# A four-layer decoder on eight cores: the unit norm moved from GpSimd's pow to Ln and Exp on ScalarE, table loads ahead of waits, and another order of all engines' work

## The chip, the cores and the metric

The kernel runs on all 8 cores of one Trainium2 chip, as the same program on each. Every core decodes two batches of the sixteen and exchanges nothing with the others. The metric is the device time of one execution in microseconds (us), taken on the slowest core. Each core has five engines, and each engine works through its own list of instructions in order: TensorE (PE; its weight loads are PEld), VectorE (DVE), ScalarE (ACT), GpSimd (POOL) and SyncE (SP), which issues the DMAs. An engine that waits for a semaphore holds up everything behind that wait in its own list.

## The reference, cut to what matters

The input is `x` (16 x 128 tokens x 128), a context of the same shape and a mask. Four layers follow one another; each has a self-attention, a cross-attention or its like, and a feed-forward part, and each part is added to `x`:

- layer 0: attention with rotary positions, retention with the context, and a feed-forward net whose weights are butterfly products (nine stages up, nine down) with a Gelu;
- layer 1: a Fourier filter whose coefficients depend on a "fractal dimension" of the first batch's first tokens after layer 0, with an error-correcting code on top; masked cross-attention; a mixture of eight linear experts;
- layer 2: attention with relative positions; relu attention; a mixture with an attention of its own;
- layer 3: a "geodesic" attention; a single-head attention; a mixture of eight two-layer nets.

The part that the change touches is in the geodesic attention. Queries and keys of each of the 16 heads (8 numbers each) are scaled to length one, and the weights come from the angle between them:

```
q, k = q / |q|, k / |k|
c = clip(q . k, -1 + 1e-7, 1 - 1e-7)
weight = (1 + arccos(...)) ** (-power), normalised over columns and rows
```

So one number per token and head, 1/|q| or 1/|k|, is needed: 32 numbers for each of the 128 tokens.

## The kernel before, in words

**Lanes.** A core works on three streams. Lanes 0 and 1 are its own two batches, 128 tokens each. Lane 2, the head lane, is the first 8 tokens of batch 0, which every core takes through layer 0 for itself, as the fractal dimension depends on them. For each engine the steps of a lane are written as a generator (`all_layers`, and `layers_1_to_3` in it), in classes `TensorStages`, `VectorStages`, `ScalarStages` and `PoolStages`. Further generators carry work that belongs to no lane: the butterfly matrices (`up_stages`, `down_stages`, with `up_copies` on ACT and `down_copies` and `up_cross` on DVE), the fractal dimension (`fractal`), the relative-position table, the lifted weights, bias rows in parts (`bias_rows_in_parts`, DVE), and fillers: 110 matmuls on PE that nobody reads.

**The order.** `interleave` takes the next step of the generator whose digit comes next in the string `ORDER[engine]`. 0, 1 and 2 are the lanes; the digits above are the other generators in the order in which the engine's block lists them (for PE: 3 up stages, 4 down stages, 5 position table, 6 fractal, 7 lifted weights, 8 fillers). The five strings are the schedule.

**Feed-forward of layer 0.** PE multiplies the weights by seven stages for up and seven for down, and each stage needs the copy of the one before (up by ACT, down by DVE). DVE then does two more up stages (`up_cross`), PE transposes the result, ACT copies it, and only then can a lane multiply with it (L554), take Gelu on ACT (`gelu`, L1305) and multiply back (L562). When the head lane has added its result (L939), the chain of the fractal dimension begins, which ends in the filter matrix `circ`.

**Attention.** For four groups of four heads, PE makes scores (L457), DVE takes the maximum and subtracts it (`shift_scores`, L904 and L905), PE transposes (L466), ACT takes Exp (L1284), PE multiplies with the values (L484), ACT copies, PE transposes back, and DVE normalises (L919, L920). The relative attention of layer 2 also writes its position scores to DRAM and reads them back skewed (L1720, L1732), and PE adds them (L448).

**The geodesic attention of a lane.** PE projects queries, keys and values (L673). ACT squares the first two (`unit_squares`, L1325) and copies the values. DVE sums the squares by head (L1043) and bounds them below (L1044). POOL raises the 32 sums to the power -1/2 (`unit_norms`, L1518). DVE makes one Newton step (`unit_apply`, L1052 to L1055) and scales the rows (L1062). PE transposes them (L679), ACT copies them (L1330), DVE spreads the keys (L885), PE makes the cosines (L476), DVE clips them (L1069). Then ACT has its long part, which it does for whole halves of 1024 columns: two Ln for each half (`cosine_logs`, L1345 and L1347), Tanh and Arctan (`angles`, L1355 and L1360), Ln and Exp again (`kernel_values`, L1368 and L1372). DVE sums the columns (L1088), PE multiplies with the values, DVE normalises (L1106 to L1109), and ACT copies the transposed result (`take_attT`, L1298).

**ACT's tables.** `use_tables` loads a set of functions by hand when another is needed: EXP_LN for Ln and Exp, one for Tanh and Arctan, one for Gelu, one for Sin. In `exponentials`, `gelu`, `gates`, `cosine_logs` and `single_exp` it stands behind the wait for the data. `angles` and `kernel_values` have it first already.

Of the kernel before, what the change touches and what calls it, by code (L numbers as in the profile page):

```python
# [18 lines left out]
ALU = mybir.AluOpType  # L19
# [34 lines left out]
SCALES = (2, 4, 8, 16, 32)  # L54
LANE_RANGE = range(LANES)
# [7 lines left out]
        "1230143330112401220051100101011001100110011001100",  # L63
    "sync":
        "11211000001",
    "tensor":
        "111111011111011021014311311313000012000000210434134320022222220120222222727242023420104202512071"
        "081678067077816011171080180708808110111111881018110180010100001118010088101000010101080118801880"
        "880110111110811018888088088808800000888088888808888811881111118111111111810000000010010101108011"
        "000110111111801008000088888188180010800000088111180801011001111001801018108110000081801008111011"  # L70
        "088800000800118188888188888101881810180881880108088180180101818801801110101001010100110000010000"
        "000110118888",
    "vector":
        "121102201108811111111008151800000000321218155121111512222222244422452022024225220020500000606277"
        "117777777107170777777717770101011110101000000111111110000101000111111101101111110101011011111010"
        "000000000000000110001100000111111111111110000000011111111000000111110100001000110000010110100111"
        "111101000010110101111111111110000000011001111000100011000101100100000010010101111011111000001110"
        "100110000111010010111110011111000000000000001011100000000111101",
    "scalar":
        "101111213313300100033322122220235012201550115445041015000555110110111100001010101011111011000000"  # L80
        "001111111001010001111100100001101010100011110010000111010101010001011110110010011011001100001100"
        "00100101",
# [35 lines left out]
def decoder_program(nc, dram, cols, out):  # L118

    with ExitStack() as whole:  # L120
# [47 lines left out]
        rows_copied = lane_sems("rows_copied")  # L168
# [655 lines left out]
        class VectorStages:  # L824
# [403 lines left out]
        class ScalarStages:  # L1228
# [51 lines left out]
            def exponentials(self, u, g, n=SEQ):  # L1280

                self.wait(shifted_psum[u])
                use_tables(EXP_LN)
                nc.scalar.activation(group_heads(sx[u], g, n), group_heads(core, g, n), ACT.Exp, scale=HSCALE)\  # L1284
                    .then_inc(probs_ready[u], 1)
# [27 lines left out]
            def gates(self, u):  # L1313
                self.wait(gate_max[u])
                use_tables(EXP_LN)
                nc.scalar.activation(gate[u][:, 48:56], gate[u][:, 8:16], ACT.Exp, bias=gate[u][:, 24:25])\
                    .then_inc(gate_exp[u], 1)
# [22 lines left out]
            def cosine_logs(self, u, half):  # L1340

                self.wait(scores_taken[u], GROUPS // 2)
                use_tables(EXP_LN)
# [41 lines left out]
            def single_exp(self, u):  # L1385
                self.wait(scores_taken[u])
                use_tables(EXP_LN)
# [107 lines left out]
        class PoolStages:  # L1495
# [13 lines left out]
            def norm(self, u, n=SEQ):  # L1509
# [66 lines left out]
        with nc.Block() as block:  # L1576
# [24 lines left out]
            def _(pool):  # L1601
# [13 lines left out]
                def lane(u):  # L1615
# [19 lines left out]
                    yield p.unit_norms(u)  # L1635
# [605 lines left out]
```

## Time and profile before

| | |
|---|---|
| median of 3 runs | 302.92 us (302.39 to 303.04) |
| the profiled execution's own time | 300.9 us |
| its span on the slowest core | 299.1 us |
| spans of the eight cores | 295.8 to 299.1 us |
| busy: PE, DVE, ACT, POOL | 249.5, 170.0, 115.1, 50.3 us |

Busy time of PE holds the fillers and counts pipelined matmuls one over the other. The span starts with the first instruction on the core and ends with its last; the execution's own time has 1.8 us more around it. A row of a timeline gives the start in us from the span's start, the busy time, engine, line, operation, tile written and tiles read, shapes, the count of instructions that were merged, and in brackets how long the engine was idle before and what ended that. The granted clock of PE is given as a share of 2.4 GHz: 1.00 is 2.4 GHz and 0.50 is 1.2 GHz.

### The profile page before, as it was taken

How to read it: one execution, taken by the hardware profiler on the slowest of the kernel's cores; microseconds unless marked ns; L12 is line 12 of the kernel's file. 1: busy time of each engine (PE TensorE's matmuls, PEld its weight loads, DVE VectorE, ACT ScalarE, POOL GpSimd, SP SyncE). 2: the span in 40 equal slices, each digit the busy share in tenths (PEclk: the TensorE clock that was granted, in tenths of full speed). 3: DMA queues.
4: the chain of work that ended last, by engine and by line, in shares of the span. 5: the costliest groups of instructions: out<-in, count | busy, mean ns of one | idle time of the engine just before them, and what ended most of it. 6: DMA issues, size and time to landing. Idle time of an engine off the chain costs nothing.

```text
span 299.1 us, 4562 instructions; the slowest of 8 cores (295.8 to 299.1 us)
## 1 busy us (share of the span) xinstructions
PE 249.5 (83%) x1770; PEld 173.8 (58%) x1770; DVE 170.0 (57%) x495; ACT 115.1 (38%) x246; POOL 50.3 (17%) x72
## 2 busy tenths in 40 slices
PE   6659899998899988999999997992831549899996
PEld 6347597675456654466446674561310138789996
DVE  2492578778356568811748777982652646543113
ACT  1113143348513142340214443330385997334230
POOL 4762020032210002010101112007035000100000
PEclk9787989999996999889999999998555556999999
DMA  6999950000000000269640000000000000000000
GB/s 184 308 346 339 334 208 5 0 1 3 0 1 2 0 2 0 45 173 256 143 88 2 1 2 0 2 1 0 0 0 1 2 0 0 2 0 2 0 2 18
DMA packets 11319, 18.52 MB, mean 62 GB/s; under 512 B 561, under 2 KB 9793, under 8 KB 10657
## 3 DMA queue, kind: packets, MB, share of 16 engines
q1 hardware_dynamic: 11298, 18.23, 20.7%
q8 instruction: 14, 0.23, 0.3%
q14 instruction: 7, 0.06, 0.1%
HBM read 14.95 MB, written 3.28 MB: 61 GB/s over the span
## 4 chain that ended last, share of the span: by engine, by line
PE 57%; DVE 18%; ACT 12%; POOL 5%; DMA 3%; issue 2%; SPq 1%; DVEq 0%; ACTq 0%
PE core L457 6%; PE own L1755 6%; PE core L466 5%; PE own L638 5%; PE core L626 5%; POOL hs L1518 4%; PE own L484 4%; DVE pT L905 4%; DVE hs L904 3%; DMA bias_rest<-in_biases 3%; PE core L431 3%; ACT L1492 3%; PE core L1768 3%; PE core L448 2%; PE core L1775 2%
## 5 line engine op out<-in xcount | busy, mean ns | idle before, releaser
L1755 PEld LDWEIGHTS own<-first 128*128 128x128 f32 x220 | 34.8, 220 | 15.1 <-issue 14.8
L1755 PE MATMUL own<-first 128*128 128x128 f32 x220 | 42.3, 318 | 0.0
L1512 POOL TENSOR_TENSOR rs<-mv,minus_half 128x1 f32<-128x1 f32 (+1 forms) x27 | 15.0, 557 | 155.9 <-DVE mv L842 155.9
L904 DVE TENSOR_REDUCE hs<-core 128x4 f32<-128x512 f32 (+1 forms) x44 | 27.9, 635 | 14.5 <-PE core L457 14.3
L466 PE MATMUL core<-first,pT 128*128 128x128 f32 x160 | 28.0, 312 | 5.8 <-DVE pT L905 5.8
L1284 ACT ACTIVATE sx<-core 128x512 f32<-128x512 f32 (+1 forms) x44 | 24.0, 560 | 20.4 <-PE core L466 19.0
L905 DVE TENSOR_TENSOR pT<-core,hs 128x512 f32<-128x512 f32 (+1 forms) x44 | 28.3, 644 | 1.2
L466 PEld LDWEIGHTS core<-first,pT 128*128 128x128 f32 x160 | 21.4, 162 | 11.2 <-DVE pT L905 9.8
L484 PE MATMUL own<-sx,v 128*32 128x128 f32 (+1 forms) x416 | 20.1, 281 | 5.4 <-DVE v L1096 5.4
L1239 ACT COPY xnT<-own 128x128 f32<-128x128 f32 (+1 forms) x24 | 6.2, 257 | 41.6 <-PE own L365 41.6
L1006 DVE SCALAR_TENSOR_TENSOR x_all<-own,gate,x_all 128x128 f32<-128x128 f32 x32 | 11.2, 349 | 18.5 <-PE own L638 17.7
L457 PE MATMUL core<-kX,qk 32*128 32x512 f32 (+1 forms) x88 | 21.5, 613 | 0.0
L484 PEld LDWEIGHTS own<-sx,v 128*32 128x32 f32 (+1 forms) x416 | 13.9, 113 | 12.7 <-DVE v L1096 7.4
L1525 POOL TENSOR_TENSOR kX<-qk,first 128x512 f32<-128x512 f32 x10 | 10.8, 1078 | 47.5 <-ACT qk L1251 43.4
L626 PE MATMUL core<-xnT,later 128*128 128x128 f32 x128 | 16.7, 276 | 0.0
L626 PEld LDWEIGHTS core<-xnT,later 128*128 128x128 f32 x128 | 15.4, 192 | 0.1
L848 DVE TENSOR_SCALAR xn<-x_all,mv,rs 128x128 f32<-128x128 f32 (+2 forms) x27 | 10.0, 369 | 7.8 <-POOL rs L1512 7.3
L679 PE MATMUL own<-first,pT 128*128 128x128 f32 x4 | 1.4, 448 | 14.8 <-DVE pT L1062 14.8
L1518 POOL TENSOR_TENSOR hs<-hs,minus_half 128x32 f32<-128x32 f32 x2 | 11.8, 5884 | 7.7 <-DVE hs L1044 7.7
L365 PE MATMUL own<-first,xn 128*128 128x128 f32 (+1 forms) x24 | 7.7, 322 | 5.9 <-DVE xn L848 4.0
L1492 ACT ACT_TABLE_LOAD x9 | 11.5, 1283 | 1.5 <-PEq L2227 0.7
L431 PE MATMUL core<-rel,qvT 32*128 32x512 f32 x32 | 11.3, 625 | 0.5 <-DVE sx L912 0.4
(266 smaller groups left out, 441.3 us busy)
## 6 DMA issues: line engine op xcount, KB each, us to landing
later<-in_later SPq DMA_DIRECT2D x1, 2404.5 KB, 21.4
later<-in_later SPq DMA_DIRECT2D x1, 2244.0 KB, 27.5
stages<-in_stages SPq DMA_DIRECT2D x2, 1024.0 KB, 13.4
later<-in_later SPq DMA_DIRECT2D x1, 2048.0 KB, 32.7
sx<-shift SPq DMA_DIRECT2D x8, 256.0 KB, 5.3
shift<-sx SPq DMA_DIRECT2D x4, 384.0 KB, 5.6
shift<-pT SPq DMA_DIRECT2D x4, 384.0 KB, 4.8
stages<-in_stages SPq DMA_DIRECT2D x2, 512.0 KB, 9.5
```

Of the source, the lines that this page charges most:

```text
L431: nc.tensor.matmul(bank(b), qvT[u][group_rows(g), later:later + SEQ], head_positions(later)[group_rows(g), :], start=True, stop=True)\
L457: nc.tensor.matmul(by_head(out, PER_GROUP), qk[u][group_rows(g), 0:n], masked_keys(u)[group_rows(g)], start=mask is None, stop=True).then_ ...
L466: last = nc.tensor.transpose(out, rows, ident)
L484: last = nc.tensor.matmul(own[u][rows:rows + 32, t * 128:t * 128 + n], v32[u][0:n, pair, 2 * b:2 * b + 2, :], sx[u][0:n, h * 128:h * 128 + ...
L626: last = nc.tensor.matmul(plane(bank(2 * u + e % 2), c), field("L3_ffn_W1")[:, a:a + 128], xnT[u][:, :], start=True, stop=True)
L904: yield from self.after(nc.vector.tensor_reduce(m, s, AX, ALU.max))
L905: nc.vector.tensor_tensor(group_heads(summed[u], g, n), s, per_head(m, n), ALU.subtract)\
L1284: nc.scalar.activation(group_heads(sx[u], g, n), group_heads(core, g, n), ACT.Exp, scale=HSCALE)\
L1492: nc.scalar.preload_act_table_set(name)
L1512: nc.gpsimd.tensor_tensor(rs[u][0:n, 1:2], mv[u][0:n, 1:2], minus_half[0:n, :], ALU.pow).then_inc(rstd_ready[u], 1)
L1518: nc.gpsimd.tensor_tensor(hs[u][:, 2 * HEADS:4 * HEADS], hs[u][:, 0:2 * HEADS], minus_half[:, :].to_broadcast([SEQ, 2 * HEADS]), ALU.pow). ...
L1755: nc.tensor.matmul(filler_out[:, 0:128], ident, ident, start=True, stop=True)
```

## The change

1. `unit_norms` is a step of ACT now, not of POOL: Ln of 2^30 times the sum of squares, and Exp of -1/2 times that, on 128 x 32 numbers, with a wait of ACT for its own Ln between the two. It makes sure of the EXP_LN set ahead of the wait for the sums. What comes out is the reciprocal norm divided by 2^15. DVE's Newton step takes 2^30 into its first constant, and the scaling of the rows (L1062) multiplies by 2^15 as well, as a `scalar_tensor_tensor` in place of a `tensor_tensor`. The Newton step stays.
2. The semaphore `rows_copied` goes, and DVE's wait for it: ACT copies the values ahead of its Ln, in its own list.
3. In `exponentials`, `gelu`, `gates`, `cosine_logs` and `single_exp`, `use_tables` moves ahead of the wait.
4. All five strings of `ORDER` are new. POOL has 47 steps for 49, ACT 202 for 200; PE has 492, DVE 447 and SP 11 as before. What moves in them, as far as the prediction speaks of it:
   - PE, layer 0: before, up stages 0 to 3 and down stage 0 stand between lane 1's transposed scores and lane 0's scores, and the other stages between lane 0's attention and the head lane's. Now all scores and weighted values of lanes 1, 0 and 2 come first, and up stage 0 follows the head lane's last weighted values. Of the three lanes' multiplications with the butterfly matrix the head lane's stands first, where lane 1's did.
   - DVE, layer 0: the first two steps of `bias_rows_in_parts` stood ahead of lane 1's `shift_scores`; now the first one stands behind lane 0's and the others later still.
   - PE, masked attention of layer 1: before, lane 0's mask and score products stand among lane 1's transposes and weighted values. Now lane 1's transposes and weighted values come together, with two mask products and lane 0's queries in between, and lane 0's scores follow lane 1's transpose back.
   - DVE, the same place: lane 1's `normalise` stood behind lane 0's first two groups of `shift_scores`; now it follows lane 1's own four groups.
   - DVE, lane 1's `unit_apply`: two of lane 0's `add_expert` steps stood ahead of it, now one does; three stand between it and `mask_keys`, and four between that and the first clip.
   - ACT, geodesic: lane 0's `unit_norms` stands directly behind its `unit_squares` and ahead of lane 1's `angles`; lane 0's `take_unit_rows` stands between lane 1's `angles` and `kernel_values`, as before.
   - PE, behind lane 1's geodesic values: 9 fillers stand between its transpose back and its output product, for 10 before.
   - SP: lane 1's result is stored ahead of lane 0's.

```diff
+LN_SHIFT = 2.0 ** 30
...
     "gpsimd":
-        "1230143330112401220051100101011001100110011001100",
+        "12031103033120210244510101011000111001100101010",
     "sync":
-        "11211000001",
+        "11211000010",
...
-                yield from self.after(nc.vector.scalar_tensor_tensor(out=t, in0=n2, scalar=-0.5, in1=r,
+                yield from self.after(nc.vector.scalar_tensor_tensor(out=t, in0=n2, scalar=-0.5 * LN_SHIFT, in1=r,
...
-                self.wait(rows_copied[u])
-                nc.vector.tensor_tensor(rows(tok[u][:, 0:256]), rows(own[u][:, 0:256]), per_head(r, HDIM), ALU.mult)\
+                nc.vector.scalar_tensor_tensor(out=rows(tok[u][:, 0:256]), in0=rows(own[u][:, 0:256]),
+                                               scalar=LN_SHIFT ** 0.5, in1=per_head(r, HDIM), op0=ALU.mult, op1=ALU.mult)\
                     .then_inc(qk_ready[u], 1)
...
             def gelu(self, u, n):
+                use_tables(GELU)
                 self.act.wait_ge(up_ready, 1)
                 self.wait(h_psum[u])
-                use_tables(GELU)
...
-                nc.scalar.copy(value_slots(u)[:, :, :, 0:HDIM], in_pairs(own[u][:, 256:384])).then_inc(rows_copied[u], 1)
+                nc.scalar.copy(value_slots(u)[:, :, :, 0:HDIM], in_pairs(own[u][:, 256:384]))
+
+            def unit_norms(self, u):
+                self.seen.next(var_ready[u], 7)
+                use_tables(EXP_LN)
+                self.wait(var_ready[u])
+                n2, r = hs[u][:, 0:2 * HEADS], hs[u][:, 2 * HEADS:4 * HEADS]
+                self.link(nc.scalar.activation(r, n2, ACT.Ln, scale=LN_SHIFT))
+                nc.scalar.activation(r, r, ACT.Exp, scale=-0.5).then_inc(rstd_ready[u], 1)
+                self.seen.next(var_ready[u], 2)
...
             def geodesic_attention(self, u):
                 yield self.norm(u)
                 yield self.unit_squares(u)
+                yield self.unit_norms(u)
                 yield self.take_unit_rows(u)
...
-            def unit_norms(self, u):
-
-                self.wait(var_ready[u])
-                nc.gpsimd.tensor_tensor(hs[u][:, 2 * HEADS:4 * HEADS], hs[u][:, 0:2 * HEADS],
-                                        minus_half[:, :].to_broadcast([SEQ, 2 * HEADS]), ALU.pow).then_inc(rstd_ready[u], 1)
-                self.seen.next(rstd_ready[u])
```

## Rows read from the trace of the kernel before

**Rows 1.** The page's first line, and its chain that ended last, by engine.

```profile
span 299.1 us, 4562 instructions; the slowest of 8 cores (295.8 to 299.1 us)
...
PE 57%; DVE 18%; ACT 12%; POOL 5%; DMA 3%; issue 2%; SPq 1%; DVEq 0%; ACTq 0%
```

**Rows 2.** Two lines of the kernel: shortest/median/longest in ns, first and last start.

```profile
L1518 POOL TENSOR_TENSOR hs<-hs,minus_half x2: 5433/5884/6336, 202.9 to 222.0; 128x32 f32<-128x32 f32 x2
...
L1492 ACT ACT_TABLE_LOAD  x9: 1283/1283/1283, 0.7 to 246.2; - x9
```

**Rows 3.** DVE's timeline, lane 1's unit norm up to the first two clips.

```profile
202.63 0.18 DVE L1044 TENSOR_SCALAR hs<-hs 128x32 f32<-128x32 f32 x1
...
208.43 0.19 DVE L1052 SCALAR_TENSOR_TENSOR hs<-hs 128x32 f32<-128x32 f32 x1 [4.84 <-POOL hs L1518]
...
211.33 1.12 DVE L1006 SCALAR_TENSOR_TENSOR x_all<-core,gate,x_all 128x128 f32<-128x128 f32 x3
213.57 1.29 DVE L1069 TENSOR_SCALAR sx<-core 128x512 f32<-128x512 f32 x2 [1.13 <-PE core L476]
```

**Rows 4.** ACT's timeline, from lane 0's squares to lane 1's last copy.

```profile
220.86 0.36 ACT L1325 ACTIVATE pT<-own 128x256 f32<-128x256 f32 x1
...
230.30 0.37 ACT L1330 COPY qk<-own 128x256 f32<-128x256 f32 x1 [3.71 <-PE own L679]
...
251.63 0.25 ACT L1298 COPY attT<-own 128x128 f32<-128x128 f32 x1
```

**Rows 5.** Stretches: length, PE, PEld, DVE, ACT, POOL busy (instructions), granted clock, DMA.

```profile
204.00:206.00 2.00, 0.00 (x0) 0.00 (x0) 0.00 (x0) 0.00 (x0) 2.00 (x1) 1.00 0.00 0
...
208.00:210.00 2.00, 0.41 (x2) 0.29 (x2) 1.43 (x6) 0.00 (x0) 0.32 (x1) 0.50 0.00 0
...
251.00:253.00 2.00, 1.44 (x22) 0.79 (x21) 1.88 (x8) 0.88 (x3) 0.00 (x0) 0.81 0.00 0
```

**Rows 6.** ACT's and DVE's timelines: operations like the added ones.

```profile
72.46 0.21 ACT L1991 ACTIVATE fractal_tile<-fractal_tile 128x5 f32<-128x5 f32 x1 [0.56 <-DVE fractal_tile L1935]
...
198.15 0.29 DVE L934 TENSOR_TENSOR x_all<-x_all,own 128x128 f32<-128x128 f32 x1
...
259.13 0.35 DVE L1124 SCALAR_TENSOR_TENSOR x_all<-own,hs,x_all 128x128 f32<-128x128 f32 x1
```

**Rows 7.** The chain that ended last, in layer 0: start, us, what.

```profile
13.91 1.65 DVE bias_bf L1865
...
25.89 1.26 PE core L1768 x8
...
33.09 0.60 ACT w_up L1980
...
58.35 0.91 PE own L554 x8
...
59.32 1.28 ACT L1492
...
65.54 0.29 DVE x_all L939
```

**Rows 8.** DVE's timeline, masked attention of layer 1.

```profile
100.43 0.69 DVE L904 TENSOR_REDUCE hs<-core 128x4 f32<-128x512 f32 x1 [6.11 <-PE core L457]
...
103.28 0.26 DVE L919 RECIPROCAL hs<-own 128x16 f32<-128x16 f32 x1
```

**Rows 9.** SP's and PE's timelines, relative attention: lane 1's positions come back.

```profile
132.82 2.63 SPq L1732 DMA_DIRECT2D sx<-shift  x4
...
140.39 1.88 PE L448 MATMUL core<-sx,first 128*128 128x512 f32 x4
```

**Rows 10.** PE's timeline (fillers), the chain (one pass), the page's groups (all passes).

```profile
246.69 2.34 PE L1755 MATMUL own<-first 128*128 128x128 f32 x10
...
262.86 0.89 PE core L626 x8
...
L626 PE MATMUL core<-xnT,later 128*128 128x128 f32 x128 | 16.7, 276 | 0.0
```

More of the change, by code:

```diff
@@ L62 @@
     "gpsimd":
-        "1230143330112401220051100101011001100110011001100",
+        "12031103033120210244510101011000111001100101010",
     "sync":
-        "11211000001",
+        "11211000010",
     "tensor":
-        "111111011111011021014311311313000012000000210434134320022222220120222222727242023420104202512071"
-        "081678067077816011171080180708808110111111881018110180010100001118010088101000010101080118801880"
-        "880110111110811018888088088808800000888088888808888811881111118111111111810000000010010101108011"
@@ L70 @@
-        "000110111111801008000088888188180010800000088111180801011001111001801018108110000081801008111011"
-        "088800000800118188888188888101881810180881880108088180180101818801801110101001010100110000010000"
-        "000110118888",
-    "vector":
[L74 to L78, printed above, removed]
+        "102111110112111110110000000010121101012210000202222102222222223403023432023432434712047342152011"
@@ new lines @@
+        "061078067771086888101011071770110111111118100818010111110010000181880811011000000810818008888810"
+        "100011111011018888080888808888000000808888888181111111111811111188818000000100010010110011000180"
+        "811111110100008800181010800000088011118888001088100111100110110810101008001018008180811180100808"
+        "800800118188818888881188001018881080101888088101801181010111110101010010100000101001100000108888"
+        "088888888888",
+    "vector":
+        "022110120110011111111200000001120821112222222280108850002520801201212051202220251244544535462776"
+        "717707717700170777717777107771011111101000000111111111100111010010110101111111111100111110001000"
+        "000000000000001100101000000111111111111101000000011111110100000111110100001000110000010110001111"
+        "110101010010110101111111111100001000011011110001000011000101100000100000011011101111111000001010"
+        "101000011000111101101011111111000000000110001100000001111000010",
@@ L79 @@
     "scalar":
-        "101111213313300100033322122220235012201550115445041015000555110110111100001010101011111011000000"
-        "001111111001010001111100100001101010100011110010000111010101010001011110110010011011001100001100"
-        "00100101",
+        "102111110010010022222302333233321505321014011500455410105551510101111111000001010101111011000000"
+        "001111111010010001111100100000110101000111101001000111101010010100010110110110010101110101001100"
+        "1000100100",
 }
@@ L167, in decoder_program @@
         early_values = lane_sems("early_values")
-        rows_copied = lane_sems("rows_copied")
         expanded = lane_sems("expanded")
@@ L1280, in exponentials @@
             def exponentials(self, u, g, n=SEQ):
+                use_tables(EXP_LN)
                 self.wait(shifted_psum[u])
-                use_tables(EXP_LN)
                 nc.scalar.activation(group_heads(sx[u], g, n), group_heads(core, g, n), ACT.Exp, scale=HSCALE)\
@@ L1313, in gates @@
             def gates(self, u):
+                use_tables(EXP_LN)
                 self.wait(gate_max[u])
-                use_tables(EXP_LN)
                 nc.scalar.activation(gate[u][:, 48:56], gate[u][:, 8:16], ACT.Exp, bias=gate[u][:, 24:25])\
@@ L1325, in unit_squares @@
                 nc.scalar.activation(squares[u], own[u][:, 0:256], ACT.Square).then_inc(h_ready[u], 1)
-                nc.scalar.copy(value_slots(u)[:, :, :, 0:HDIM], in_pairs(own[u][:, 256:384])).then_inc(rows_copied[u], 1)
+                nc.scalar.copy(value_slots(u)[:, :, :, 0:HDIM], in_pairs(own[u][:, 256:384]))
+            def unit_norms(self, u):
+                self.seen.next(var_ready[u], 7)
+                use_tables(EXP_LN)
+                self.wait(var_ready[u])
[3 more added lines that the diff above has]
+                self.seen.next(var_ready[u], 2)
             def take_unit_rows(self, u):
@@ L1340, in cosine_logs @@
             def cosine_logs(self, u, half):
+                use_tables(EXP_LN)
                 self.wait(scores_taken[u], GROUPS // 2)
-                use_tables(EXP_LN)
                 c, below = self.halves(sx[u])[half], self.halves(pT[u])[half]
@@ L1385, in single_exp @@
             def single_exp(self, u):
+                use_tables(EXP_LN)
                 self.wait(scores_taken[u])
-                use_tables(EXP_LN)
                 nc.scalar.activation(sx[u][:, 0:128], own[u][:, 0:128], ACT.Exp, scale=DIM ** -0.5,
@@ L1634, in lane @@
                     yield p.norm(u)
-                    yield p.unit_norms(u)
+                    p.seen.next(var_ready[u])
+                    p.seen.next(rstd_ready[u])
                     yield p.norm(u)
```

## The prediction, made before the changed kernel was run

> **What bounds the kernel now.** I read the page first: its span and the chain of work that ended last. No engine fills the span. The chain passes from engine to engine, over half of it through PE, and POOL has 5% of it [rows 1]. That is much for an engine that does so little, so the list of POOL's instructions by line came next. Two of them, the two unit norms, take 5.43 and 6.34 us [rows 2]; both are in the chain, and no other engine covers the first. Then I read the timelines of DVE and ACT around them. The reader is to see two different things there. Lane 1's pow is a plain hole: DVE ends the sums at 202.81, fills 0.74 us with lane 0's work, idles for 4.84, and goes on with the Newton step at 208.43 [rows 3]. Lane 0's pow is not: ACT has lane 1's angles to do meanwhile and idles for only 3.71 before it copies lane 0's rows [rows 4]. From lane 0's squares at 220.86 to lane 1's last copy at 251.63 ACT bounds the kernel, and the rest waits for it. Third, the table of stretches with the granted clock: in the hole PE has nothing to do, and its clock, 1.00 at 204 to 206, is 0.50 at 208 to 210 and comes back only at 251 to 253 [rows 5].
>
> **The sum is made against the profiled execution's own time,** 300.9 us, which is 2.0 below the median of the runs, 302.92. The result is moved up by those 2.0 at the end.
>
> *Lane 1's norm.* Removed: 5.62 us from the end of the sums to the Newton step [rows 3], of which the pow is 5.43 [rows 2], so that two handovers cost 0.19. Added: Ln and Exp on 128 x 32 numbers, and three handovers, about 0.28. The trace has a Ln on 128 x 5 at 0.21 [rows 6] and an ACT copy of 128 x 256 at 0.37 [rows 4]. I take 0.23 each, as 32 columns are nearest to 5. That makes 0.74, with ends at 0.70 and 1.02. Gain 4.9 (4.6 to 4.9). The EXP_LN set is loaded at that point, as Exp ran last, so that no load is added; nine loads in all stay nine [rows 2]. By the Trainium skill (ScalarE: Activation LUTs, "Table sets: the hidden batching unit") exp and ln stand together in one set of that name; were it otherwise, the pair would need two more loads of 1.28 each in each lane. The scaling of the rows changes its form: on 128 x 128 the two forms took 0.29 and 0.35 [rows 6], so I charge 0.1 at twice the width. The removed wait for the values' copy was over long before; nothing comes of it.
>
> *Lane 1's rows to the first Ln.* Before, 208.43 to 214.86 (213.57 and 1.29), 6.4 us, with DVE idle for 1.13 at the end of it while PE makes cosines at 1.2 GHz [rows 3, 5]. Without the hole the clock should stay at 1.00 here and the cosines take half as long. By the Trainium skill (TensorE: Matmul & The Clock Gate, "What's actually happening") PE's clock follows how busy PE has been of late, and the rows fall as that says. But then DVE is the limit, as the new order gives it seven of lane 0's expert steps (0.37 each by the 1.12 for three [rows 3]) ahead of the clips: Newton step and scaling 1.1, three steps 1.1, keys 0.7, four steps 1.5, two clips 1.3, together 5.7. Gain 0.7 (0 to 1.1). Lane 0's next norm runs through PE, DVE and ACT between the halves of lane 1's logarithms, and the clock helps there too: 1.0 (0 to 1.4). So lane 0's squares come 4.9 - 0.1 + 0.7 + 1.0 = 6.5 us earlier.
>
> *Lane 0's norm.* From its squares on ACT is full. The idle 3.71 goes [rows 4]. Instead ACT waits for DVE's sums ahead of the angles, about 0.8, and does Ln and Exp, 0.46 and 0.09 for the link between them. Lane 0's rows are then ready while ACT does lane 1's angles. Gain 3.7 - 1.3 = 2.4. The ends are 0 (the rows are late again, since DVE has lane 1's second logarithm difference between them) and 3.7. The geodesic part thus gives 8.9, and not the 10.3 that two pows less two times 0.74 would make: most of the second pow was covered.
>
> *The table loads.* The hoist acts where a load stands behind a wait. Only Gelu's does: PE's product takes 0.91 from 58.35 on, and then comes 1.28 of load, all on the chain [rows 7]. In the new list it runs beside that product, so at most 0.9 is gained; angles and kernel values had it first already. Hidden otherwise, and free if the cover is gone, as ACT idles there.
>
> *The order in layer 0.* Two things get shorter. The bias casts stood ahead of lane 1's first group, the first for 1.65 [rows 7] and a second much like it; they go behind other work, 3.3 at most. And the head lane's product comes first: from lane 1's product at 58.35 to the head lane's result at 65.54 are 7.2 us, and a product (0.91), a short Gelu, a product back and handovers are some 3 of them, so up to 4 goes, the 0.9 of the load among it. One thing gets later: four up stages ran from 25.89 to 33.69 [rows 7], and now start behind all three lanes' attention. In the worst case these 7.8 us come back in full, less the 4 of the head lane: a loss of 3.8. In the best case 7.3 are gained. I take 3, above the middle, since lane 0's attention, which stood behind those stages, comes forward by as much.
>
> *The order in layer 1.* DVE ends lane 1's four groups at 94.32, idles 6.11 and reaches lane 1's normalise at 103.28, behind lane 0's groups [rows 8]. Between the two lane 1 needs five steps (transpose, Exp, values, copy, transpose back), none above the 0.69 of DVE's own step, some 3 us. So it can be 6 earlier, and with it all that lane 1 does until its positions are written. Their return is issued at 132.82, and PE takes them at 140.39 [rows 9]; that trip moves along. Lane 0's groups are queued behind lane 1's on DVE and PE, and if lane 0 turns into the late one nothing is left. I take 4 (0 to 6).
>
> *Elsewhere* (140 to 200 us, the last nets) the lists hardly differ: 0, and 1 either way. The 9 fillers for 10 ahead of lane 1's output cost PE nothing directly. SP's swapped stores cost nothing, as each waits for its own lane. POOL loses two instructions, and nobody waits for it instead.
>
> Sum: 8.9 + 3 + 4 = 15.9 us off 300.9, which is 285.0, and with the 2.0 up to the median **287.0 us**.
>
> **The rivals.**
>
> *The order gives nothing.* Lane 0 or the stages take back in layers 0 and 1 what lane 1 gains. For it: PE is in 57% of the chain [rows 1], and its list is as long as before. Against it: the hole of 6.11 on DVE is a matter of order alone [rows 8]. Only the 8.9 are left: 300.9 - 8.9 + 2.0 = 294.0.
>
> *The order gives its full ends.* 7.3 and 6 with 8.9 is 22.2: 280.7. For it: both are on one chain, one behind the other. Against it: the moved stages.
>
> *The hole is filled by other waits.* Lane 0's expert steps ahead of lane 1's keys and the two new waits of ACT eat the geodesic part down to the idle times that are sure to go, 4.84 less 0.74, and the order loses the 3.8 of its worst case: about 0.3 is left, and 302.6 is no change.
>
> *Slower: the clock does not come back for the last nets.* The last stage is 32 passes of 8 matmuls (16 of L626 for the hidden layer, by the 128 of its row, and as many for the product back). A pass takes 0.89 at 2.4 GHz, while ten fillers at 1.2 GHz take 2.34, which makes 1.87 for 8 [rows 10]: 1.0 more a pass. Before, the clock rises at about 251.4 after a stretch of fillers [rows 5], and there are fewer of them now. From 16 passes at 1.2 GHz on the gain is gone; 20 passes give 287.0 + 20 = 307. Against it: the passes themselves keep PE busy without a break. The page of the clock named above has activity release the throttle, which speaks against it as well.
>
> **How the numbers follow.** Chances: my forecast 0.52, the order gives nothing 0.25, its full ends 0.15, filled by other waits 0.04, the clock 0.04. About 0.2% is what a measurement of this kernel can tell from no change. Faster by more: the first three, and half of the fourth, 0.94. Within 0.2%: the other half of the fourth, 0.02. Slower: 0.04. The likeliest case alone has 283 to 291, from the ends of the order terms that I took. The range 280 to 295 takes in the two neighbours; about 0.15 is left outside, the slow case and the edges of the fast one among it.
>
> **What would show it.** Right: no POOL instruction above 1.1 us behind layer 0; a Ln and an Exp of about 0.23 on ACT behind each lane's squares, and the Newton step 0.7 to 1.0 behind the sums; clock 1.00 during lane 1's cosines; ACT with no idle above 1 us from lane 0's squares to its last Exp, and 28 to 29 us from those squares to lane 1's copy, where there were 30.8; nine table loads, Gelu's beside PE's product. In layer 0 the head lane's result before 65.54 by about 3; in layer 1 lane 1's normalise some 4 us behind its last group, for 9. The forecast is wrong if lane 1's positions come back later than 133 or 134 us, or if ACT waits for lane 0's rows again.

## The result, and the profile after

The changed kernel takes **280.76 us** (median of 4 runs, 280.45 to 281.87), the kernel before 302.98 on the same chip: a ratio of 0.9275, 95% interval 0.9246 to 0.9305. The forecast was 287.0, in a range of 280 to 295. So the sign and the range held, but the time lies below the 283 to 291 of the likeliest case alone, and on the 280.7 of the rival in which the order gives its full ends. The profiled execution took 280.87, of which the span is 279.1; the one of before took 300.9, which is 2.1 below this median. 20.0 of the 22.2 can therefore be looked for in the two traces.

The page's first line and its chain that ended last, by engine, to be held against [rows 1]:

```profile
span 279.1 us, 4562 instructions; the slowest of 8 cores (276.3 to 279.1 us)
...
PE 53%; DVE 25%; ACT 14%; issue 3%; DMA 3%; POOL 2%; SPq 0%; DVEq 0%
```

POOL's 5% have become 2%. Next the chain through the geodesic attention (start, us, what), where [rows 3, 4] were read before:

```profile
192.29 0.39 ACT pT L1325
...
193.16 0.19 DVE hs L1044
193.37 0.24 ACT hs L1333
193.64 0.24 ACT hs L1334
193.97 0.20 DVE hs L1052
...
199.36 1.16 ACT pT L1354
...
204.15 0.28 ACT pT L1325
...
205.38 0.23 ACT hs L1334
205.62 1.28 ACT L1502
...
210.81 0.26 ACT qk L1339
...
232.13 0.16 ACT attT L1298
```

The reader is to see three things. From the end of lane 1's sums to its Newton step (L1052) it is 0.63, where it was 5.62. From lane 1's squares to lane 0's (both L1325; ACT's timeline starts them at 192.29 and 204.05) it is 11.8, where it was 19.1 (201.76 to 220.86). And from lane 1's first Ln (L1354) on the chain never leaves ACT for more than lane 0's sums, until lane 1's last copy (L1298, 232.04 in the timeline): 28.0 from lane 0's squares to that copy, for 30.8. Together 10.1 are gained between lane 1's squares and lane 1's copy. Nine table loads are in the trace as before, so the pair of Ln and Exp brought none. This agrees with the Trainium skill (ScalarE: Activation LUTs, "Table sets: the hidden batching unit"), by which exp and ln stand together in one set.

The stretches of this part, where [rows 5] had a clock of 0.50 from 208 on (length, then PE, PEld, DVE, ACT and POOL busy with their instructions, then the granted clock):

```profile
198.00:200.00 2.00, 1.37 (x6) 0.42 (x6) 1.93 (x6) 0.64 (x1) 0.00 (x0) 0.95 0.00 0
200.00:204.00 4.00, 2.41 (x5) 1.35 (x5) 2.86 (x6) 3.94 (x5) 0.55 (x1) 0.50 0.00 0
...
232.00:236.00 4.00, 3.47 (x47) 2.51 (x47) 2.78 (x14) 1.44 (x6) 0.55 (x1) 1.00 0.00 0
```

PE is still at 2.4 GHz when it makes lane 1's cosines and falls to 1.2 only when they are done. On this core it is back at 2.4 ahead of the last nets. On cores 0, 1 and 3 it comes back later; on core 0, lane 1's copy is at 227.99, and behind it stands

```profile
230.00:232.00 2.00, 2.00 (x29) 1.74 (x32) 0.78 (x6) 0.38 (x2) 0.55 (x1) 0.50 0.00 0
```

From that copy to the end these three cores take 48.3, the other five 47.05, and all eight took 47.4 to 47.5 before.

In front of all this stand 9.5 more: lane 1's squares start at 192.29, for 201.76. ACT's timeline at the end of layer 0, for [rows 7], where the load stood behind the product at 59.32:

```profile
57.45 1.28 ACT L1502 ACT_TABLE_LOAD   x1
58.86 0.74 ACT L1309 ACTIVATE pT<-own,up_bias 128x8 f32<-128x8 f32 x4
```

And DVE's timeline in masked attention, for [rows 8], where the normalise came 9 us behind lane 1's last group:

```profile
88.36 0.69 DVE L905 TENSOR_TENSOR pT<-core,hs 128x512 f32<-128x512 f32 x1
92.03 0.26 DVE L919 RECIPROCAL hs<-own 128x16 f32<-128x16 f32 x1 [2.98 <-PE own L511]
```

The head lane's result is at 61.26 (65.54 before), lane 1's normalise at 92.03 (103.28), and the positions' return is issued at 122.85 (132.82 in [rows 9]).

These are the slowest cores of the two traces, and core 2 of the kernel before is not like its seven others in masked attention. Its hole of 6.11 [rows 8] is 3.1 on each of them. Here is the end of the same hole on core 0, and then the stretch from 94 to 96 on core 0 and on core 2:

```profile
97.02 0.69 DVE L904 TENSOR_REDUCE hs<-core 128x4 f32<-128x512 f32 x1 [3.10 <-PE core L457]
...
94.00:96.00 2.00, 2.00 (x19) 1.16 (x20) 0.00 (x0) 0.82 (x2) 0.00 (x0) 1.00 0.00 0
...
94.00:96.00 2.00, 2.00 (x11) 2.00 (x10) 0.33 (x1) 1.42 (x3) 0.00 (x0) 0.50 0.00 0
```

So some 3 of the 6.11 came with the clock of that one core. In the median of the eight cores, lane 1's first masked group starts at 88.7 before and 81.6 after, its positions' return is issued at 129.5 and 121.3, and its squares start at 200.5 and 190.0. Of these 10.5, 7.1 are gained up to masked attention, 1.1 from there to the return, and 2.3 behind it.

All runs follow. "Median core" is the median of the eight spans in the profiled execution; the time is that of the slowest core, and the two can move apart. Executions in which the cores of one die ran longer at a lower clock are left out of the times (two of the four of old_masked, which has no ratio), and old_rest, whose profiled execution was one, has the median of cores 0 to 3 in the last column.

| run | median us | ratio to before, 95% interval | median core |
|---|---|---|---|
| before (profiled) | 302.98 | 1 | 297.8 |
| changed kernel | 280.76 | 0.9275 (0.9246 to 0.9305) | 277.2 |
| after_again | 280.37 | 0.9228 (0.9186 to 0.9271) | 276.1 |
| pow_both | 291.09 | 0.9581 (0.9530 to 0.9633) | 286.8 |
| pow_lane1 | 286.55 | 0.9411 (0.9350 to 0.9473) | 283.3 |
| pow_lane0 | 286.41 | 0.9423 (0.9364 to 0.9482) | 280.7 |
| pow_lane0_moved | 283.36 | 0.9363 (0.9323 to 0.9404) | 278.8 |
| pow_lane1_fillers | 289.98 | 0.9552 (0.9502 to 0.9602) | 286.6 |
| lnexp_old_lists | 293.71 | 0.9654 (0.9589 to 0.9719) | 289.8 |
| old_until_codes | 288.51 | 0.9508 (0.9474 to 0.9543) | 282.8 |
| old_masked | 286.05 | none | 280.2 |
| old_rest | 283.85 | 0.9342 (0.9310 to 0.9374) | 278.9 |
| tables_late | 280.19 | 0.9266 (0.9230 to 0.9303) | 277.2 |
| bias_early | 283.22 | 0.9344 (0.9310 to 0.9378) | 279.7 |

### The profile page after: what moved, and what is told of

It is laid out like the page before. It is cut to its first block, busy times and chain, and to the rows that moved or that the text cites. A ratio compares the mean times of both kernels' runs of the same rounds, so it can differ in the third digit from the quotient of the medians.

```text
span 279.1 us, 4562 instructions; the slowest of 8 cores (276.3 to 279.1 us)
## 1 busy us (share of the span) xinstructions
PE 240.4 (86%) x1770; PEld 171.4 (61%) x1770; DVE 164.4 (59%) x495; ACT 115.9 (42%) x250; POOL 36.9 (13%) x70
## 3 DMA queue, kind: packets, MB, share of 16 engines
q1 hardware_dynamic: 11298, 18.23, 22.2%
## 4 chain that ended last, share of the span: by engine, by line
PE 53%; DVE 25%; ACT 14%; issue 3%; DMA 3%; POOL 2%; SPq 0%; DVEq 0%
PE own L1759 6%; PE own L638 5%; PE core L626 5%; PE core L457 5%; DVE hs L904 5%; DVE pT L905 4%; PE own L484 4%; DVE x_all L1006 4%; PE core L466 3%; PE core L1772 3%; PE core L448 3%; DMA first<-in_first 3%; PE core L1779 2%; PE core L431 2%; ACT L1502 2%
## 5 line engine op out<-in xcount | busy, mean ns | idle before, releaser
L1759 PE MATMUL own<-first 128*128 128x128 f32 x220 | 40.2, 315 | 0.0
L466 PE MATMUL core<-first,pT 128*128 128x128 f32 x160 | 25.1, 290 | 2.8 <-DVE pT L905 2.7
L466 PEld LDWEIGHTS core<-first,pT 128*128 128x128 f32 x160 | 19.1, 149 | 8.9 <-DVE pT L905 5.5
L484 PE MATMUL own<-sx,v 128*32 128x128 f32 (+1 forms) x416 | 18.9, 281 | 6.0 <-DVE v L1096 5.9
L484 PEld LDWEIGHTS own<-sx,v 128*32 128x32 f32 (+1 forms) x416 | 13.3, 112 | 11.8 <-DVE v L1096 8.3
L457 PE MATMUL core<-kX,qk 32*128 32x512 f32 (+1 forms) x88 | 19.4, 598 | 0.4 <-POOL kX L1528 0.2
L1528 POOL TENSOR_TENSOR kX<-qk,first 128x512 f32<-128x512 f32 x10 | 10.3, 1039 | 40.4 <-ACT qk L1251 37.8
L365 PEld LDWEIGHTS own<-first,xn 128*128 128x128 f32 (+1 forms) x24 | 3.4, 147 | 16.4 <-DVE xn L848 9.8
L848 DVE TENSOR_SCALAR xn<-x_all,mv,rs 128x128 f32<-128x128 f32 (+2 forms) x27 | 9.0, 335 | 5.7 <-POOL rs L1522 5.4
L1502 ACT ACT_TABLE_LOAD x9 | 11.5, 1283 | 0.9 <-PEq L2231 0.7
L431 PE MATMUL core<-rel,qvT 32*128 32x512 f32 x32 | 10.2, 626 | 0.1
L841 DVE BATCH_NORM_STATS2 stats<-x_all 128x6 f32<-128x128 f32 (+1 forms) x27 | 7.4, 284 | 4.4 <-DMA x_all<-in_head_x 3.8
## 6 DMA issues: line engine op xcount, KB each, us to landing
later<-in_later SPq DMA_DIRECT2D x1, 2404.5 KB, 21.7
```

The source lines that it names most:

```text
L431: nc.tensor.matmul(bank(b), qvT[u][group_rows(g), later:later + SEQ], head_positions(later)[group_rows(g), :], start=True, stop=True)\
L457: nc.tensor.matmul(by_head(out, PER_GROUP), qk[u][group_rows(g), 0:n], masked_keys(u)[group_rows(g)], start=mask is None, stop=True).then_ ...
L466: last = nc.tensor.transpose(out, rows, ident)
L484: last = nc.tensor.matmul(own[u][rows:rows + 32, t * 128:t * 128 + n], v32[u][0:n, pair, 2 * b:2 * b + 2, :], sx[u][0:n, h * 128:h * 128 + ...
L1502: nc.scalar.preload_act_table_set(name)
L1759: nc.tensor.matmul(filler_out[:, 0:128], ident, ident, start=True, stop=True)
```

## The experiments

**First pair: the norms and the lists, one without the other.** Theory A: the gain is a sum of stretches on one chain. Rival B: the new lists carry it, and would have covered the pows.

pow_both, the changed kernel with the pows back:

```diff
-                yield self.unit_norms(u)
+                if u not in POW_LANES:
+                    yield self.unit_norms(u)
...
+                    if u in POW_LANES:
+                        yield p.unit_norms(u)
```

> The changed kernel, its lists and its table loads, but the unit norm of both lanes by pow on POOL again (the ACT step leaves its list, the POOL step comes back behind the norm before it). Theory A, the gain is a sum of stretches on one chain and the norms are about 10 of it: 280.8 + 9 to 10 = 290 to 291; two pows of 5.4 to 6.3, the clock at 1.2 GHz during lane 1's cosines. Rival B, the new lists would have covered most of the pows, and it is they that carry the gain: 286 or less.

lnexp_old_lists, the changed kernel in the lists of before, with ACT's norm step put right behind the squares of its lane and POOL's two pow steps taken out (of the five lists two are shown):

```diff
     "gpsimd":
-        "12031103033120210244510101011000111001100101010",
+        "12301433301124012200511001010110011001100101100",
     "sync":
-        "11211000010",
+        "11211000001",
...
```

> The changed kernel's steps and table loads in the lists of the kernel before, the norm's ACT step right behind the squares of its lane. Theory A, the norms give the same in either order: 302.9 - 9 to 10 = 293 to 294, which is also what the rival of the prediction in which the order gives nothing stood for (294.0). Rival B, the lists are needed for it: 298 or more.

Measured 291.09 and 293.71, both as theory A has it. By the ratios the norms take 0.0346 off in the old lists and 0.0306 to 0.0353 in the new ones, 9.3 to 10.7 us of 303; the lists take 0.0419 off with the pows and 0.0379 to 0.0426 without, 11.5 to 12.9 us. Within these ranges the two parts add up, and the larger one is the order, for which the forecast had 7. The norms' part in the old lists holds the table loads' new place too, which gave nothing measurable by itself (tables_late below).

The traces tell more finely how far they add. From lane 1's squares to lane 1's copy it is 49.9 on every core of the kernel before, 40.9 in the median of the cores in lnexp_old_lists, 50.8 on every core of pow_both and 39.7 in the changed kernel. So in this stretch the norms give 9.0 in the old lists and 11.1 in the new ones; the order takes 0.9 there with pow and gives 1.2 with Ln and Exp.

**Second pair: one lane's pow at a time.** The same edit with POW_LANES = (1,) and (0,).

> The changed kernel with pow for lane 1 alone; lane 0 keeps Ln and Exp. Theory A: 5.6 from lane 1's sums to its Newton step again, the clock falls in that hole, lane 0's squares come 5 to 7.3 later and all of it reaches the end: 286 to 288. Rival B, DVE's and PE's other work fills the hole: 283 or less.

> The changed kernel with pow for lane 0 alone; lane 1 keeps Ln and Exp. Theory A, ACT has lane 1's angles to do beside that pow, so most of it is covered: 2.4 to 2.8 more, 283.2 to 283.6, with ACT idle by 3 to 4 ahead of lane 0's rows. Rival: nothing covers it, and the pow less Ln and Exp comes on top in full: 5.7 more, 286.5.

pow_lane1 came as expected: 286.55, and 18.2 from lane 1's squares (192.07) to lane 0's (210.24). pow_lane0 missed: 286.41 is the rival's number, and 32.6 from lane 0's squares (203.64) to the copy (236.28) are 4.7 more than in the changed kernel, not 2.4 to 2.8. It is the same 4.7 on all eight cores. The rest of the 6 is not the pow's: on this core the clock is 0.50 until 240, and the way from the copy to the end is 48.4, for 47.05 where the clock is back in time. That the time agrees with the rival's 5.7 is thus chance. DVE's timeline of pow_lane0 shows where the 4.7 come from:

```profile
204.49 0.18 DVE L1046 TENSOR_SCALAR hs<-hs 128x32 f32<-128x32 f32 x1
210.29 0.19 DVE L1054 SCALAR_TENSOR_TENSOR hs<-hs 128x32 f32<-128x32 f32 x1 [5.62 <-POOL hs L1536]
...
210.85 1.22 DVE L1082 TENSOR_TENSOR pT<-pT,sx 128x1024 f32<-128x1024 f32 x1
```

L1082 at 210.85 is lane 1's second logarithm difference. In the new list of DVE it is queued behind lane 0's Newton step (L1054), which waits for the pow; lane 1's angles wait for L1082. In the list of before it stood ahead of them. So the next run moved that one step, in DVE's list:

```diff
     "vector":
...
-        "110101010010110101111111111100001000011011110001000011000101100000100000011011101111111000001010"
+        "110101010010110101111111111100001000011011110001000011000101100100000000011011101111111000001010"
```

> As pow_lane0, with one step of DVE moved: lane 1's second logarithm difference goes ahead of lane 0's Newton step, as in the kernel before. Theory C, formed on pow_lane0: its 4.7 between lane 0's squares and lane 1's last copy are not the pow itself but the step queued behind it on DVE, on which lane 1's angles wait. Then 2.4 to 2.8 of the 4.7 stay (30.4 to 30.8 from the squares to the copy, for 32.6), ACT waits ahead of lane 0's rows and no longer ahead of the angles, and the time falls by about 2 against pow_lane0. Rival, the pow's length counts wherever the step stands: no change within 0.7.

283.36: 3.1 less by the medians, 1.8 by the ratios. The chain of pow_lane0_moved goes through the pow to lane 0's rows and no longer through L1082:

```profile
203.79 0.28 ACT pT L1332
...
204.80 6.35 POOL hs L1536
...
211.26 0.20 DVE hs L1054
...
213.14 0.37 ACT qk L1346
...
234.57 0.16 ACT attT L1305
```

In ACT's timeline this is 30.8 from squares (203.69) to copy (234.48), as expected: 1.8 less than pow_lane0, with a pow that even took 6.35 and not 5.43. It is 30.8 on all eight cores, for 32.6 on all eight of pow_lane0. Another 1.4 lie behind the copy, where the slowest core takes 47.05 here. Theory C holds: of the pow's 4.7, 1.9 belong to the step queued behind its user, and 2.8 stay.

**The clock's part.** In pow_lane1 the clock falls in the hole. The next run keeps PE busy there, with 42 digits 8 ahead of lane 1's transposes:

```diff
-FIRST_FILLERS, FILLERS = 50, 110
+FIRST_FILLERS, FILLERS = 50, 152
...
-        "811111110100008800181010800000088011118888001088100111100110110810101008001018008180811180100808"
+        "811111110100008800181010800000088011118888001088100111100110110810101008001018008888888888888888"
+        "888888888888888888888888888180811180100808800800118188818888881188001018881080101888088101801181"
...
```

> As pow_lane1, with 42 more filler matmuls on PE in the hole of lane 1's pow, ahead of the transposes of its rows; nothing waits for them. Forecast and theory A: the clock stays at 1.00 during lane 1's cosines, and from lane 1's squares to lane 0's it takes 16.6 (1.7 less than the 18.3 of pow_lane1; the changed kernel has 11.8), as the clock's part of the gain was put at 0.7 and 1.0. Rival D, DVE is the limit there in any case and the clock gives nothing: 18.0 to 18.3. Rival E, the clock is most of it and the pow's own wait is partly filled: 15 or less.

The run was slower, 289.98, because a filler step is two matmuls of 0.11 and I had counted it as one. PE's timeline of pow_lane1_fillers:

```profile
193.53 9.76 PE L1777 MATMUL own<-first 128*128 128x128 f32 x86
203.13 0.38 PE L681 MATMUL own<-first,pT 128*128 128x128 f32 x2
...
204.70 1.13 PE L478 MATMUL core<-kX,qk 32*128 32x512 f32 x6 [0.63 <-DVE kX L887]
```

and of pow_lane1:

```profile
199.91 0.69 PE L681 MATMUL own<-first,pT 128*128 128x128 f32 x2 [5.70 <-DVE pT L1065]
...
201.78 2.09 PE L478 MATMUL core<-kX,qk 32*128 32x512 f32 x6
```

The fillers run 3.6 past the end of the rows' scaling (199.55), so from squares to squares it is 20.1 and none of the three numbers. But behind the transposes (L681) the question can be read: to lane 0's squares it is 8.8 (203.13 to 211.91) at 2.4 GHz, 10.3 (199.91 to 210.24) at 1.2, and 8.9 in the changed kernel (195.13 to 204.05). The clock's part is 1.5, near the 1.7 of the forecast; that reading was made afterwards, and the run's time shows nothing of it.

**Where the order gives.** Theory A wants the parts of the order to add. Each of three runs puts one stretch back, cut where both lists have done the same steps: ahead of masked attention (behind 125 steps of PE, 141 of DVE, 62 of ACT, 26 of POOL) and where the positions are written (209, 214, 98, 33, and 9 of SP). The first line of ACT's or POOL's list stands for all.

old_until_codes, the old lists up to the first cut:

```diff
     "gpsimd":
-        "12031103033120210244510101011000111001100101010",
+        "12301433301124012200511001011000111001100101010",
...
     "scalar":
-        "102111110010010022222302333233321505321014011500455410105551510101111111000001010101111011000000"
+        "101111213313300100033322122220235012201550115445041015000555110101111111000001010101111011000000"
...
```

> The changed kernel with the lists of the kernel before from the start until masked attention (layer 0 and the code stage behind it), on PE, DVE, ACT and POOL; all behind that in the new order. Theory A, each stretch gives its own part and the parts add: 4.3 to 5.3 more than the changed kernel, as the head lane's result stood 4.3 later and lane 1's first masked group 5.3 later. The forecast had 3 there. Rival, the lanes come level into masked attention only with the new lists, and its gain goes too: 8 or more.

old_masked, the old lists between the two cuts:

```diff
     "scalar":
-        "102111110010010022222302333233321505321014011500455410105551510101111111000001010101111011000000"
+        "102111110010010022222302333233321505321014011500455410105551510110111100001010101011111011000000"
...
```

> The changed kernel with the lists of the kernel before from masked attention until the positions are written, new order ahead of it and behind it. Theory A: 4.5 to 6 more than the changed kernel, with DVE's hole of about 6 back between lane 1's and lane 0's groups. The forecast had 4. Rival, lane 0 is no later by it and takes the gain back behind the trip of the positions: 2 or less.

old_rest, the old lists behind the second cut:

```diff
     "gpsimd":
-        "12031103033120210244510101011000111001100101010",
+        "12031103033120210244510101011000111001100101100",
     "sync":
-        "11211000010",
+        "11211000001",
...
```

> The changed kernel with the lists of the kernel before from the positions to the end (the norm's ACT step stays right behind its squares). Theory A and the forecast: no change within 1. Rival, the new list of the geodesic attention, with lane 0's expert steps and Newton steps put between lane 1's, carries a part of its gain: 2 to 4 more.

after_again, the changed kernel with no edit, as their base:

> The changed kernel itself, as the base of the three runs beside it: 0.9275 of the kernel before, some 280.8 to 282.

Against after_again the times are 8.1, 5.7 and 3.5 more. That is 17.3 in all, where all three together (lnexp_old_lists) cost 11.5 to 12.9: as times, the parts do not add. In the table's last column they seem to: 6.7, 4.1 and 2.8 more in the median core, 13.6 in all, against 13.7. But that rests on one execution of old_masked. The profiled one took 285.11, the least of the four, with a median core of 280.2; the other one that its time rests on (286.98) has 284.2, 8.1 more than after_again. So it isn't shown that the parts add; old_masked is worth 4 to 8.

By its time, old_until_codes is the rival's "8 or more", but not by the rival's reason. Lane 1's first masked group comes 5.9 to 6.9 later in it (87.4 in the median of the cores, for 81.6 in the changed kernel and 80.5 in after_again), and from there to the positions' return it takes only 0.7 more (40.1 for 39.3 to 39.4): the gain of masked attention stays. old_masked brings back 2.0 up to that return (41.4); the hole on DVE is 3.1 on five of its cores and 4.5 on three, not 6. In old_rest, 3.5 more, the rival was right.

What differs most in old_masked is how the cores of one run spread. The spans of cores 6 and 7 in the profiled execution:

```profile
core 6: 283.3 us, clock 0.892
core 7: 277.6 us, clock 0.932
```

and its stretch from 112 to 136, where the positions are scored, on core 6 and then on core 7:

```profile
112.00:136.00 24.00, 23.68 (x68) 13.45 (x69) 5.42 (x11) 4.26 (x10) 1.58 (x2) 0.50 0.68 156
...
112.00:136.00 24.00, 22.35 (x88) 12.47 (x87) 8.96 (x17) 5.00 (x12) 1.58 (x2) 0.86 0.67 176
```

The same lists, one core all the time at 1.2 GHz and the other mostly at 2.4, with PE shown busy in both; core 0 and core 2 of that run are at 0.51 and 0.57, and those three are its slowest. From the positions' return to lane 1's squares they take 74.3 to 74.7, the other five 68.7 to 71.7. In the changed kernel and in after_again no core's clock from 112 to 136 is below 0.79. What decides on which core the clock stays down is open, and so is whether the old lists bring it down more often.

In old_until_codes the chain begins elsewhere. First that run, then the changed kernel:

```profile
5.27 10.37 DMA bias_rest<-in_biases
15.73 1.41 DVE bias_bf L1869
...
18.55 0.62 DVE hs L904
```

```profile
1.80 7.29 DMA first<-in_first
9.14 0.89 PE own L365 x3
...
16.71 0.62 DVE hs L904
...
35.78 1.83 PE core L1772 x8
...
50.76 0.60 ACT w_up L1984
...
57.97 1.79 PE own L554 x16
```

In the old list DVE stands at the bias cast until the biases have landed, and lane 1's first group stands behind it: 9.6 behind the first transpose (8.94 on PE's timeline), for 7.5 in the changed kernel. In [rows 7] the same cast is at 13.91; I read it as 1.65 of work and missed that the biases' transfer, in that chain too, ends at 13.8, right ahead of it. One more run moves the cast alone:

```diff
     "vector":
-        "022110120110011111111200000001120821112222222280108850002520801201212051202220251244544535462776"
+        "022110120110088111111112000000011202111222222220108850002520801201212051202220251244544535462776"
...
```

> The changed kernel with the first bias cast and its remainder ahead of lane 1's first group on DVE, as in the kernel before. Theory F, formed on the traces: in the old list DVE stands there until the biases have landed (13.9 to 15.7), so that the chain starts with that transfer and not with the first one, and lane 1's first group stands 9.2 to 9.6 behind the first transpose instead of 6.5 to 7.5; all of these 2 to 3 reach the end: 282.5 to 284. The forecast had up to 3.3 there for two casts of 1.65. Rival, the up stages behind the attention set the end of layer 0 and hide it: no change within 0.7.

283.22: 2.9 more than after_again, inside theory F's 282.5 to 284. But its DVE timeline shows another mechanism than that theory:

```profile
15.92 0.42 DVE L872 TENSOR_TENSOR qk<-pT 128x256 f32<-128x256 f32 x1
16.26 0.62 DVE L1869 CAST bias_bf<-bias_rest 96x896 bf16<-96x896 f32 x1
16.91 1.81 DVE L1872 SCALAR_TENSOR_TENSOR bias_rest<-bias_bf,first,bias_rest 96x896 f32<-96x896 bf16 x1
18.67 0.66 DVE L904 TENSOR_REDUCE hs<-core 128x4 f32<-128x512 f32 x1
```

There is no idle time ahead of the cast, since DVE has both lanes' ropes to do first and the biases are there by then. What is seen here is the 2.4 of the two operations themselves; the other 0.5 of the time is not placed. The forecast's mechanism, with up to 3.3, was enough for this run; the wait for the transfer is seen only in the old list.

**The table loads.** The five use_tables calls behind their waits again:

```diff
-                use_tables(GELU)
                 self.act.wait_ge(up_ready, 1)
                 self.wait(h_psum[u])
+                use_tables(GELU)
```

> The changed kernel with the five table loads behind the waits again. Forecast: only Gelu's shows, at most 0.9 more. From the trace of the changed kernel: that load ends ahead of the up product, so all of its 1.28 comes back, and nothing elsewhere, 282 at most. Rival, loads ahead of the waits matter in several places: 2.5 or more.

280.19, no difference from after_again. ACT's timeline of tables_late:

```profile
58.30 1.28 ACT L1502 ACT_TABLE_LOAD   x1 [1.42 <-DVE up_bias L1889]
59.60 1.77 ACT L1309 ACTIVATE pT<-own,up_bias 128x8 f32<-128x8 f32 x8
```

The load stands behind its waits, and from the up product's start (57.27) to the head lane's result (61.61) it is 4.3, for 3.3 in the changed kernel (57.97 to 61.26). So 1.0 comes back at that place, close to the forecast's 0.9 at most and short of the 1.28 that I had read off the trace. The time doesn't show it, as one such part is within the spread of the runs.

## Why the prediction was right, and where it was not

- **Lane 1's norm**, 4.9: right. Sums to Newton step 5.62 before, 0.63 after, 5.0 gained; Ln and Exp took 0.24 each.
- **Lane 1's rows to the first Ln, and lane 0's next norm**, 0.7 and 1.0: the sum of 6.5 to lane 0's squares came as 7.3. The clock did stay at 1.00 during lane 1's cosines, and it gave 1.5.
- **Lane 0's norm**, 2.4: 2.8 (30.8 less 28.0). That about half of the second pow is covered holds for the old list of DVE only. In the new list pow_lane0 shows 4.7, as lane 1's next step is queued behind it.
- **The geodesic part**, 8.9: 10.1 in the two traces. By the runs the norms alone give 9.3 to 10.7.
- **The table loads**, at most 0.9: 1.0 at the place, nothing in the time.
- **The order in layer 0**, 3: this is the term that failed. With the code stage behind it, the gain is 7.1 in the median of the cores of the two traces; taken back, the two cost 6.7 in the median core and 8.1 in time. The bias casts alone, of which "3.3 at most" was said, cost 2.9. The loss that I set against them, up to 7.8 for the later up stages, did not come: the first starts 9.9 later (35.78 for 25.89), but with less work between the stages the copy of the last, 50.76, is only 3.1 later than before (47.62 in the chain of before), and the product behind them starts at 57.97, for 58.35. How the rest divides among the head lane's earlier attention and the Gelu behind the product wasn't tried.
- **The order in layer 1**, 4: the size is near, the reading behind it was not. The hole of 6.11 was called "a matter of order alone"; on the seven other cores it is 3.1, and the rest was the clock of the one core that was read. In the median of the cores 1.1 are gained up to the positions' return, and 2.3 from there to the squares, in stretches in which the clock of single cores moves. Taken back, it costs 4 to 8, by which execution is read.
- **Elsewhere**, 0 and 1 either way: wrong by 2 or 3. old_rest costs 2.8 in the median core and 2.0 to 3.5 by the ratios to the two base runs. The larger part lies between lane 1's and lane 0's squares: 13.2 to 13.7 on seven of its cores, for 11.7 to 11.8, and 11.9 on core 7. On core 2 the clock falls while PE makes the cosines (0.67 from 194 to 198), on core 7 when they are done. lnexp_old_lists shows the same: 11.9 on cores 1 and 2, and 13.65 on core 4, where the clock falls at 208, while the cosines are still made. So without the hole the clock can still fall there, and the new list behind the positions is what keeps it up; the forecast had put that down to the missing hole alone.
- **The rivals.** "The order gives nothing" (294.0) is what lnexp_old_lists measured, 293.71, and the order gives 12 or so on top. "Full ends" (280.7) was nearest, though not by its parts: it had 8.9, 7.3 and 6, and the traces have 10.1, 7.1 and 3.4 (medians of the cores). The clock came back for the last nets, on three cores late and at a cost of 1.2, and no other wait filled the hole.

So the geodesic terms were right in mechanism, and 1.2 too small in sum. The order was sized at 7 where it gave 11.5 to 12.9 by the runs, and its term for layer 0 was less than half of what was gained there. That the time still lies in the range, 0.8 above its lower end, comes from the range having been drawn as far as that rival; there is luck in it. I charged a moved stage with its whole length as a possible loss and took a value in between. The trace of before did show room for it: the stages took 21.7 from the start of the first to the last copy there (25.89 to 47.62), and 15.0 in the changed kernel.

## What to carry to other kernels

Cost a slow operation by what is queued behind the instruction that waits for it, not by its own length alone: lane 0's pow cost 2.8 or 4.7, by the place of one step on another engine. When a list is written anew, look in the old one for an engine that stands at a transfer early in its list, as the chain may begin there. Before a hole is put down to order, read it on several cores: 6.1 on the slowest core was 3.1 on the seven others. And where parts are measured one by one, read the same stretch on all cores and in more than one execution, for the clock of single cores can be as large as the part.

## What the hardware showed that I had not expected

The granted clock of a stretch is not fixed by the lists. In old_masked it is 0.50 on core 6 from 112 to 136 with PE shown busy for 23.68 of the 24 us, and 0.86 on core 7 with the same instructions in the same order; their spans are 283.3 and 277.6. In the kernel before, core 2 is at 0.50 from 92 to 98 and core 0 at 1.00. By the Trainium skill (TensorE: Matmul & The Clock Gate, "What's actually happening") activity releases the throttle. Core 6 differs from that, as its clock stays down while PE is shown busy, and the measurement decides here; a busy share in the profile is modelled, so it may not be the activity that the page means.
